# A token-shift transformer on eight cores: new engine orders, scores and values in two blocks each, rotary swap in one operation

**Profiler page.** One profiled execution on the slowest core, in us unless ns is written; L12 is line 12 of the kernel. 1 busy time (PEld: TensorE's weight loads), 2 busy tenths in 40 slices (PEclk: granted clock), 3 DMA queues, 4 the chain that ended last, 5 costly groups with the idle time before them and its releaser, 6 DMA issues.

```text
span 673.7 us, 25992 instructions; the slowest of 8 cores (669.9 to 673.7 us)
## 1 busy us (share of the span) xinstructions
PE 576.7 (86%) x10661; PEld 456.2 (68%) x10661; DVE 509.5 (76%) x1033; ACT 505.2 (75%) x1121; POOL 486.7 (72%) x309
## 2 busy tenths in 40 slices
PE   3227167899999999999999999999999999999883
PEld 1015145677777777777777778777777777777672
DVE  6987247888878877788778788787887777788533
ACT  2512038778899988999988899889998998888710
POOL 2574277988778887798878778877889777877201
PEclk9757678899999999999999999999999999999976
DMA  7210133322243352433523433523334221222200
GB/s 186 91 32 1 32 96 83 91 70 64 69 100 100 98 136 69 99 92 86 124 70 79 94 75 94 135 69 99 101 98 136 58 65 47 53 58 62 71 8 14
DMA packets 46506, 53.95 MB, mean 80 GB/s; under 512 B 15797, under 2 KB 27957, under 8 KB 46389
## 3 DMA queue, kind: packets, MB, share of 16 engines
q1 hardware_dynamic: 45141, 51.62, 29.8%
q10 hardware_dynamic: 1248, 0.66, 0.4%
HBM read 19.30 MB, written 0.33 MB: 29 GB/s over the span
## 4 chain that ended last, share of the span: by engine, by line
PE 55%; DMA 13%; POOL 6%; DVE 6%; ACT 4%; issue 4%; SPq 0%; POOLq 0%; DVEq 0%; ACTq 0%
PE bank L1090 15%; DMA x_tok<-x_tok 11%; PE bank L1133 8%; PE bank L1145 8%; PE bank L1035 7%; PE sim L1122 6%; PE bank L1070 5%; PE bank L1161 3%; POOL rn L742 2%; PE sim L1113 2%; ACT prob L840 1%; DMA w_whole<-wqkv 1%; DVE x_tok L959 1%; PE bank L1140 1%; PE bank L1171 1%
## 5 line engine op out<-in xcount | busy, mean ns | idle before, releaser
L742 POOL TENSOR_TENSOR rn<-ss,neghalf 128x16 f32<-128x16 f32 x60 | 174.5, 2908 | 40.3 <-DVE ss L883 38.6
L840 ACT ACTIVATE prob<-sim,off,qsc 128x64 f32<-128x64 f32 x480 | 145.1, 440 | 2.0 <-DVE off L907 1.6
L679 POOL TENSOR_TENSOR rot_k<-k_tok,tab 128x1024 f32<-128x1024 f32 x30 | 71.1, 2371 | 54.3 <-DVE k_tok L893 54.3
L881 DVE TENSOR_REDUCE ss<-sq 128x16 f32<-128x1024 f32 x60 | 73.2, 1220 | 46.1 <-ACT sq L804 46.1
L1090 PE MATMUL bank<-w_hi,xs_hi 128*128 128x512 f32 x180 | 86.2, 479 | 9.4 <-DVE rot_q L683 5.1
L683 POOL TENSOR_TENSOR rot_k<-k_tok,tab 128x512 f32<-128x512 f32 x60 | 75.5, 1281 | 0.0
L1090 PE MATMUL bank<-w_hi,xs_lo 128*128 128x512 f32 x180 | 72.8, 404 | 0.0
L1090 PE MATMUL bank<-w_lo,xs_hi 128*128 128x512 f32 x180 | 72.7, 404 | 0.0
L752 POOL TENSOR_TENSOR rot_k<-rot_k 128x1024 f32<-128x1024 f32 x30 | 71.0, 2365 | 2.4
L1035 PE MATMUL bank<-turn_sb,rot_q 128*128 128x128 f32 x480 | 65.5, 283 | 0.6 <-DVE oT L928 0.6
L1133 PE MATMUL bank<-wo_sb,oT 128*128 128x128 f32 x480 | 62.5, 284 | 0.0
(11 more groups left out here) (146 smaller groups left out, 1303.7 us busy)
## 6 DMA issues: line engine op xcount, KB each, us to landing
v_win<-v_tok SPq DMA_DIRECT2D x180, 128.0 KB, 3.0
w_whole<-wqkv SPq DMA_DIRECT2D x18, 512.0 KB, 4.1
v_win<-v_tok SPq DMA_DIRECT2D x108, 64.0 KB, 2.1
wo_sb<-wo SPq DMA_DIRECT2D x6, 512.0 KB, 5.8
w_sb<-w SPq DMA_DIRECT2D x6, 384.0 KB, 5.8
w_sb<-w2b SPq DMA_DIRECT2D x6, 192.0 KB, 5.7
x<-x SPq DMA_DIRECT2D x30, 31.8 KB
x_tok<-x_tok SPq DMA_DIRECT2D x25, 31.8 KB
```

The lines of the kernel that those rows point to most:

```text
L679: eng.tensor_tensor(heads(dst[:, 0, :]), heads(src), tab[:, b, n, t, :].unsqueeze(1).to_broadcast([P, m, DH]), ALU.mult)
L742: nc.gpsimd.tensor_tensor(rn[:, w, :], ss[:, w, :], neghalf[:], ALU.pow).then_inc(rn_ready[w], 1)
L840: i = nc.scalar.activation(prob[:, h, :], sim[:, h % 2, (h // 2) * KEYS:(h // 2 + 1) * KEYS], ACT.Exp, bias=off[:, h:h + 1], scale=qsc[:, ...
L881: nc.vector.tensor_reduce(ss[:, w, :], heads(sq[:]), AX, ALU.add).then_inc(ss_ready[w], 1)
```

**Old kernel.**

| | before |
|---|---|
| time, median of 2 runs | 676.45 us (676.11 to 676.79) |
| the profiled execution: its time, span of its slowest core | 675.5 us, 673.7 us |
| PE, PEld, DVE, ACT, POOL busy | 86%, 68%, 76%, 75%, 72% of the span |
| 300 to 360 us: PE, PEld, DVE, ACT, POOL busy of 60 us | 59.01, 47.53, 49.62, 52.96, 49.66 |
| same stretch: granted clock of PE, DMA share | 1.00, 0.38 |
| 0 to 60 us: PE busy, granted clock | 17.60, 0.72 |
| 640 to 674 us: PE busy, granted clock | 19.57, 0.70 |
| chain that ended last | PE 55%, DMA 13% (x_tok 11%), POOL 6%, DVE 6%, ACT 4% |
| turn_input start, two steps in a row | 404.22 and 422.34 us |
| in the chain, one projection (3 matmuls) | 0.71 to 0.90 us |
| in the chain, 4 transposes of keys | 0.44 us |
| in the chain, 8 transpose matmuls, 6 FFN products | 0.88, 0.86 us |
| second FFN product in the chain (x6) | 0.68 us |

**Computes.**

```python
def shift_tokens(t):                       # half the features come from the token before
    a, s = jnp.split(t, 2, -1)
    s = jnp.pad(s, ((0, 0), (1, 0), (0, 0)))[:, :-1]
    return jnp.concatenate([a, s], -1)
...
q = l2norm(q) * qs; k = l2norm(k) * ksc
q = q * cos * scale + rotate_half(q) * sin * scale
k = k * cos * inv + rotate_half(k) * sin * inv
# windows of 32 queries see their own 32 keys and the 32 before
sim = jnp.einsum('bhwie,bhwje->bhwij', bq, bk2) * QK_SCALE
attn = jax.nn.softmax(jnp.where(mask, -big, sim), -1)
out = jnp.einsum('bhwij,bhwje->bhwie', attn, bv2) @ Wo
...
a, gate = jnp.split(xn @ W1 + b1, 2, -1)
return a * jax.nn.gelu(gate, approximate=False) @ W2 + b2
...
for i in range(6):
    x = attn_layer(shift_tokens(x), ...) + x
    x = ffn_layer(shift_tokens(x), ...) + x
```

**Change tried.** Every engine's order within a step is rewritten. On PE the scores of a tile are issued as two blocks of 64 matmuls (before: four of 32), with the mask products on their own ahead of them; the values remain two blocks, of 32 and 96; projections start the step, the second half of the probability transposes moves to the next step, and the second FFN product and the input transpose stand earlier. Gate products go to bank 7 beside the attention output, linear products to bank 6 beside the normed transpose. On DVE and ACT the pieces are in another order, partly a step earlier. The multiplication by the swapped halves in rotate() is one operation with a negative stride instead of two. SP's order of weight loads is changed in the same manner (not shown).

```diff
@@ -633,11 +633,11 @@
         z_norm = sem("z_norm")
 
 
-        gate_ps = bank[6][:, 0:3 * P].rearrange("p (c t) -> p c t", t=P)
+        fn_ps = bank[6][:, 3 * P:4 * P]
+        lin_ps = bank[6][:, 0:3 * P].rearrange("p (c t) -> p c t", t=P)
         ffn_ps = bank[6][:, 0:P]
         xs_ps = bank[6][:, 3 * P:4 * P]
-        fn_ps = bank[7][:, P:2 * P]
-        lin_ps = bank[7][:, 0:3 * P].rearrange("p (c t) -> p c t", t=P)
+        gate_ps = bank[7][:, 0:3 * P].rearrange("p (c t) -> p c t", t=P)
         wo_ps = bank[7][:, 3 * P:4 * P]
         turn_ps = (bank[2], bank[3])
@@ -674,14 +674,13 @@
 
             b, t = layer(g) % 2, g % NT
             m = src.shape[1] // DH
-            v4 = dst[:, 1, :].rearrange("p (h a d) -> p h a d", a=2, d=DH // 2)
             s4 = src.rearrange("p (h a d) -> p h a d", a=2, d=DH // 2)
+            swapped = bass.AP(tensor=s4.tensor, offset=s4[:, :, 1:2, :].offset, ap=[s4.ap[0], s4.ap[1], [-(DH // 2), 2], [1, DH // 2]])
             eng.tensor_tensor(heads(dst[:, 0, :]), heads(src),
                               tab[:, b, n, t, :].unsqueeze(1).to_broadcast([P, m, DH]), ALU.mult)
-            for a in range(2):
-                half = tab[:, b, n + 1, t, a * (DH // 2):(a + 1) * (DH // 2)]
-                i = eng.tensor_tensor(v4[:, :, a, :], s4[:, :, 1 - a, :],
-                                      half.unsqueeze(1).to_broadcast([P, m, DH // 2]), ALU.mult)
+            i = eng.tensor_tensor(dst[:, 1, :].rearrange("p (h a d) -> p h a d", a=2, d=DH // 2), swapped,
+                                  tab[:, b, n + 1, t, :].rearrange("p (a d) -> p a d", a=2).unsqueeze(1).to_broadcast([P, m, 2, DH // 2]),
+                                  ALU.mult)
             return i
 
...
@@ -756,18 +756,18 @@
                 nc.gpsimd.memset(v_win[:, :, 0], 0.0).then_inc(halo_zero, 1)
 
                 for s in STEPS:
-                    if tile(s - 1):
-                        rotate_k(s - 1)
                     if tile(s - 4):
                         rstd_of(pool, fmv, fve, frs, 1, f_aggr, f_var, f_rstd, s - 4 + 1)
                     if tile(s - 1):
                         inverse_norms(s - 1, 0)
-                    if tile(s) and layer(s) + 1 < DEPTH and s % NT >= 2:
-                        low_part(pool, layer(s) + 1, s % NT - 2)
                     if tile(s):
                         inverse_norms(s, 1)
-                    if tile(s - 5) and s - 5 >= LAST:
-                        t = s - 5 - LAST
+                    if tile(s - 1) and layer(s - 1) + 1 < DEPTH and (s - 1) % NT >= 2:
+                        low_part(pool, layer(s - 1) + 1, (s - 1) % NT - 2)
+                    if tile(s):
+                        rotate_k(s)
+                    if tile(s - 4) and s - 4 >= LAST:
+                        t = s - 4 - LAST
                         rstd_of(pool, zmv[:, t], zve[:, t], zrs[:, t], 1, z_aggr, z_var, z_rstd, t + 1)
 
@@ -842,32 +842,33 @@
                     i.then_inc(exp_ready, 1)
 
                 for s in STEPS:
-                    if tile(s - 1):
-                        read_k(s - 1, 1)
-                    if tile(s) and layer(s) + 1 < DEPTH and 1 <= s % NT <= 3:
-                        high_part(act, layer(s) + 1, s % NT - 1)
                     if tile(s - 4):
                         gelu(s - 4)
-                    if tile(s):
+                    if tile(s - 2):
+                        read_probs(s - 2, 1)
+                    if tile(s - 1) and layer(s - 1) + 1 < DEPTH and 1 <= (s - 1) % NT <= 3:
+                        high_part(act, layer(s - 1) + 1, (s - 1) % NT - 1)
+                    if tile(s):
+                        square_q(s, 0)
                         square_q(s, 1)
-                        square_q(s, 0)
                     if tile(s - 1):
                         exponentials(s - 1)
                     if tile(s):
                         read_q(s, 0)
+                        copy_v(s, 1)
                         copy_v(s, 0)
-                        read_q(s, 1)
                     if tile(s - 1):
                         read_probs(s - 1, 0)
                     if tile(s):
-                        copy_v(s, 1)
-                    if tile(s - 1):
-                        read_probs(s - 1, 1)
+                        read_q(s, 1)
+                    if tile(s + 1):
+                        copy_k(s + 1, 1)
                     if tile(s):
                         read_k(s, 0)
                     if tile(s + 1):
                         copy_k(s + 1, 0)
-                        copy_k(s + 1, 1)
+                    if tile(s):
+                        read_k(s, 1)
                     if tile(s - 3):
                         affine(s - 3)
...
@@ -978,52 +981,56 @@
                     nc.vector.tensor_scalar(x_rows[:, t, :], x_rows[:, t, :], zmv[:, t, 0, 0:1], zrs[:, t, 0:1],
                                             ALU.subtract, ALU.mult).then_inc(z_norm, 1)
 
+                def scale_tables(t):
+                    first = 2 * (t % NT - 2)
+                    if first == 0:
+                        dve.wait_ge(qk_loaded, 16 * (layer(t) + 2))
+                    for c in range(2):
+                        i = scale_table(nc.vector, layer(t) + 1, first + c)
+                    if first:
+                        i.then_inc(tab_ready, 1)
+
                 for s in STEPS:
-                    if tile(s - 6) and s - 6 >= LAST:
-                        final_norm(s - 6 - LAST)
-                    if tile(s - 3):
-                        normalise_values(s - 3, 1)
-                        normalise_values(s - 3, 0)
-                    if tile(s - 5):
-                        add_ffn(s - 5)
-                        if s - 5 >= LAST:
-                            final_sum(s - 5 - LAST)
-                    if tile(s - 3):
-                        read_values(s - 3, 1)
-                    if tile(s - 4):
-                        statistics(s - 4)
+                    if tile(s - 5) and s - 5 >= LAST:
+                        final_norm(s - 5 - LAST)
+                    if tile(s):
+                        split_input(s)
                     if tile(s - 1):
                         squared_norms(s - 1, 0)
-                    if tile(s):
-                        split_input(s)
+                    if tile(s - 1) and layer(s - 1) + 1 < DEPTH and 2 <= (s - 1) % NT <= 3:
+                        scale_tables(s - 1)
                     if tile(s - 4):
                         normalise(s - 4)
-                    if tile(s) and layer(s) + 1 < DEPTH and 2 <= s % NT <= 3:
-                        if s % NT == 2:
-                            dve.wait_ge(qk_loaded, 16 * (layer(s) + 2))
-                        for c in range(2):
-                            i = scale_table(nc.vector, layer(s) + 1, 2 * (s % NT - 2) + c)
-                        if s % NT == 3:
-                            i.then_inc(tab_ready, 1)
                     if tile(s - 2):
                         sums(s - 2)
                     if tile(s):
                         squared_norms(s, 1)
-                        if s % NT == 0:
-                            dve.wait_ge(tab_ready, layer(s) + 1)
-                        rotate_q(s, 0)
                     if tile(s - 3):
                         read_values(s - 3, 0)
+                    if tile(s):
+                        rotate_q(s, 0)
+                    if tile(s - 4):
+                        gate_values(s - 4)
                     if tile(s - 1):
                         maxima(s - 1)
                         offsets(s - 1)
                     if tile(s):
                         scale_k(s)
-                        rotate_q(s, 1)
                     if tile(s - 3):
                         add_attention(s - 3)
+                    if tile(s):
+                        rotate_q(s, 1)
                     if tile(s - 4):
-                        gate_values(s - 4)
+                        add_ffn(s - 4)
+                        if s - 4 >= LAST:
+                            final_sum(s - 4 - LAST)
+                    if tile(s - 2):
+                        normalise_values(s - 2, 1)
+                        normalise_values(s - 2, 0)
+                    if tile(s - 3):
+                        statistics(s - 3)
+                    if tile(s - 2):
+                        read_values(s - 2, 1)
 
             @block.tensor
@@ -1049,27 +1056,34 @@
 
                 def turn_probs(a, h):
                     wait_tile(pe, exp_ready, a)
-                    wait_last(pe, (tq_read[h], a + 1), ((o_ready[0], to_read[1])[h], a - 1))
+                    if h == 0:
+                        wait_last(pe, (tq_read[0], a + 1), (o_ready[0], a - 1))
+                    else:
+                        wait_last(pe, (tk_read[1], a + 1), (to_read[1], a - 1))
                     turn(h, [[prob[:, 2 * i:2 * i + 2, :]] for i in pairs_of(h)], tp_done[h])
 
                 def turn_k(g, h):
```

(134 more changed lines are left out.)

**Estimate beforehand.** TensorE's work and, nearly equal, the loop from second FFN product through row shift to transpose set the 18.1 us step; 0.3 to 0.4 us saved against a longer wait was netted at 2 to 9 us: 670 us, likely 656 to 682.

**Effect.** New time over old: 1.017, so slower.

The changed kernel takes 687.5 us (median of 9 runs) against 676.6 us before (median of 8). The ratio is 1.017, with a 95% interval of 1.015 to 1.019; runs in which one die showed a lower granted clock than the other are left out of it. The change made the kernel slower by 11 us.

What follows compares the result with a forecast made beforehand.

Steps and rivals of the forecast that it cites:

- The step that failed: GpSimd's order of work within a step: the prediction had no term for it and gave no size.
- Fewer entries into the small tiles: TensorE's score tiles: two of four entries removed, about 0.17 us idle at each, saving 0.3 to 0.4 us a step.
- The wait for the shifted rows: TensorE ahead of the input transpose: wait for shifted x_tok rows grows from 0.34 to about 0.6 us.
- The rotary swap in one operation: VectorE's rotation: 0.75 us in two operations becomes about 0.6, saving about 0.14 us per half.
- The net without the collision: Whole kernel: net gain of 0.05 to 0.3 us a step, 2 to 9 us over 30 steps.
- The strongest way to slower: ScalarE, about 90% busy, releases three pieces late by 0.3 us each: 695 us; slower by over 2% had chance 0.10.

**Why the prediction was wrong.**

I predicted 670 us with a range of 656 to 682 us, and the kernel took 687.5 us. The main cause of the measured loss is a collision between VectorE and GpSimd that the sum did not contain.

- **The step that failed: GpSimd's new order was put at nothing.** The prediction put a price on TensorE's blocks, the rotation and the row shift. It had no term for the new order on GpSimd and gave no reason for leaving it out. The change moved the subtraction that makes the low weights of the next layer (128x1024, 2.37 us) behind GpSimd's second power, and there it meets a product of 128x16 numbers on VectorE (`qsc`, the scale of the scores). That product is held until the subtraction ends: mostly 1.70 us and not 0.17 us, in 14 steps on each core. The attention sum, the FFN sum and the row shift stand behind it, so these steps take 19.05 us where the others take 17.85 us. With the subtraction cut to 16 columns the changed kernel took 671.6 us. With a power of 16 columns in its place, which keeps GpSimd busy for 2.9 us, it took 675.2 us, and the product was not held. With only the subtraction put back between GpSimd's two powers it took 681.6 us, and a hold of 1.30 us fell on another small operation of VectorE, the clamp of the sums of squares. The old kernel with nothing but this subtraction moved took 699.5 us. So the collision is worth 12.3 us with GpSimd as busy as it was, and 15.9 us with the subtraction's own time: more than the whole loss of 11 us.

- **How it could have been seen.** The trace of the kernel before had the sign of it. The clamp of 128x16 sums of squares takes 0.17 us alone, but VectorE on core 1 shows

```profile
403.86 0.49 DVE L883 TENSOR_SCALAR ss<-ss 128x16 f32<-128x16 f32 x1
409.73 0.64 DVE L883 TENSOR_SCALAR ss<-ss 128x16 f32<-128x16 f32 x1
```

and GpSimd at the same time

```profile
401.96 2.36 POOL L752 TENSOR_TENSOR rot_k<-rot_k 128x1024 f32<-128x1024 f32 x1
407.94 2.38 POOL L138 TENSOR_TENSOR w_lo<-w_whole,w_hi 128x1024 fp32r<-128x1024 f32 x1
```

Both clamps ended 0.03 to 0.05 us after an operation of GpSimd on 1024 columns. What such a hold costs there, no run isolates: the step of core 1 with the second one took 18.12 us, as most do, and a step of core 0 with a hold of 0.70 us took 18.52 us. The Trainium skill, "SBUF — State Buffer", section "Who interferes with whom", names a mechanism: VectorE's operations of the copy and tensor_scalar kind in a 2-port mode share a pair of ports with GpSimd, and whichever comes second is blocked for the whole instruction of the other. The ends that coincide within 0.05 us agree with it; that `qsc` and the clamp ran in such a mode, no trace shows. The same section says that an operation of VectorE with two SBUF inputs contends with GpSimd's reads; the two such operations behind `qsc` start only after the subtraction, and no run here shows them held by themselves.

- **Fewer entries into the small tiles: right in sign, and the price was right.** I counted 0.3 to 0.4 us a step for two entries fewer. The changed kernel with four score blocks in place of two had short steps of 18.2 us and not 17.8 us, 0.4 us longer. What I missed is that the first value block now follows the scores directly, so there are three stretches of small tiles a step and not six. Over the same 15 steps of core 1 (tile passes 10 to 24) PE was busy for 267.1 us before and 257.4 us after, 0.65 us less a step.

- **The wait for the shifted rows: right in direction, too small.** The forecast was that TensorE's wait ahead of the input transpose grows from 0.34 us to 0.6 us; it grew to 1.0 us. I had blamed VectorE's rotation ahead of the FFN sum. With the sum put ahead of the rotation the kernel took 689.3 us, so that is not what sets it. The attention sum now comes so close ahead of the FFN sum that the two row shifts queue behind each other on SyncE: 5.25 us from the issue of the first to the transpose, whichever of the two orders VectorE has.

- **The rotary swap in one operation: small, as said.** In VectorE's second half of the rotation two operations of 0.75 us together became one of 0.68 us; I had said 0.6 us. No run isolates it.

- **The net without the collision: right in sign, too large, and its sum did not give its range.** The forecast was a gain of 6.5 us. With the collision gone and GpSimd as busy, the changed kernel took 675.2 us, where the kernel before took 675.9 us in the same series: no gain that is clear of the noise. With the subtraction cut to 16 columns it took 671.6 us, 0.6% less than before, but then GpSimd has less to do as well, so that this number lies near 670 us is in part luck. The forecast gain of 0.05 to 0.3 us a step does not follow from its terms: 0.3 to 0.4 us saved, less a wait longer by 0.26 us, leaves 0.04 to 0.14 us. The steps without the subtraction did get 0.25 us shorter (18.1 to 17.85 us), but the pauses told last below took part of that back.

- **The strongest way to slower named the wrong engine.** I put it at 695 us through ScalarE, which was to release TensorE late. No wait of TensorE for ScalarE appears among those of the changed kernel from 120 to 600 us, on any core.

- **A remainder lies in pauses of TensorE that stay open.** From 120 to 600 us TensorE stands still for 1.2 to 3.4 us on each core of the kernel before with nothing in the trace that it waits for; in the changed kernel it is 3.5 us (core 4) to 9.9 us (core 0). Core 4 went from 671.7 to 678.4 us, 6.7 us; core 0, the slowest in the profiled execution, went from 670.6 to 687.1 us, and one of its pauses, of 3.7 us, lies in a step of 22.9 us. With the subtraction cut to 16 columns the changed kernel has such pauses too (3.5 to 10.0 us a core), and the old kernel with only the subtraction moved has few (1.4 to 4.5 us). So they came with the rest of the new order and not with the collision. What causes them, no run here tells.

**What to carry to other kernels.**

When work on GpSimd is moved, look at what VectorE does in the new window, not only at whether GpSimd is idle there: in this kernel a subtraction of 1024 columns holds a product of 16 columns until it ends. An operation whose duration has two values in one trace, with its end on the end of another engine's operation, is a sign of such a collision; here it was booked as busy time. And where two small DMAs in one queue end a chain, the later one's time can hang on the earlier one: here, bringing its own input forward gave nothing (689.3 us against 687.5 us).

**What the runs showed of the hardware.**

- GpSimd's power of 128x16 elements takes 2.9 us and does not hold VectorE's product of 128x16 elements (0.16 us in the middle of it), while its subtraction of 128x1024 elements, 2.37 us, holds it to the end (1.70 us). The Trainium skill, same page and section, has the first to come keep the port pair for the whole instruction; for the power, the trace with the power in the subtraction's place does not agree, or the power is done with its reads and writes for most of its 2.9 us. Which of the two, no run here tells.

- TensorE's granted clock fell after a gap. Windows of the changed kernel, core 0 (busy time of PE, PEld, DVE, ACT, POOL, then the granted clock, DMA share, GB/s):

```profile
344.00:348.00 4.00, 4.00 (x117) 3.55 (x116) 4.00 (x7) 3.56 (x8) 4.00 (x2) 1.00 0.39 102
...
352.00:356.00 4.00, 1.12 (x3) 0.93 (x4) 1.13 (x4) 1.72 (x6) 3.92 (x3) 0.68 0.09 20
356.00:360.00 4.00, 4.00 (x19) 3.70 (x18) 0.93 (x2) 0.39 (x1) 1.76 (x3) 0.50 0.00 0
```

and TensorE's timeline in the same stretch:

```profile
354.88 0.80 PE L1104 MATMUL bank<-w_hi,xs_lo 128*128 128x512 f32 x1 [3.71 <-issue]
...
356.75 1.05 PE L1042 MATMUL bank<-turn_sb,o_tok 128*128 128x128 f32 x4
...
360.75 0.60 PE L1042 MATMUL bank<-turn_sb,prob 128*128 128x128 f32 x4
```

TensorE was at full clock, 2.4 GHz, stood still for 3.7 us between two matmuls of one projection, with nothing in the trace that it waited for, and then worked at half of it, 1.2 GHz, for some 6 us: 4 transposes took 1.05 us and not 0.60 us. In 4 us windows from 134 to 618 us, three of the eight cores (0, 4 and 6) had such a fall in the profiled execution after the change and none before. Short waits of 1.0 us in every step did not lower the clock: on core 1 it was 1.00 from 180 to 600 us.
